# Two feed-forward stages without GpSimd, adapters as stacked fp32r products, and ternary size passes spread over three stages

**Profiler page.** How to read it: one execution, slowest core, us unless ns; L and a number is a source line. 1 busy time by engine, 2 the same in 40 slices (tenths; PEclk the granted TensorE clock), 3 DMA queues, 4 the chain that set the end, 5 groups by cost and what they waited for, 6 DMA issues and landing times.

```text
span 536.4 us, 8677 instructions; the slowest of 8 cores (527.6 to 536.4 us)
## 1 busy us (share of the span) xinstructions
PE 493.0 (92%) x3235; PEld 402.8 (75%) x3235; DVE 351.5 (66%) x654; ACT 322.3 (60%) x552; POOL 310.7 (58%) x157
## 2 busy tenths in 40 slices
PE   7878788999799986998899999999999999998993
PEld 7877665777576885998878888978888888645871
DVE  1599824331446676897997768778868877844444
ACT  1212121443445777999898879687877886725443
POOL 0756650644556315888988779679777974720000
PEclk9889899999899998999999999999999999998998
DMA  7486975499999427675458864865587654483000
GB/s 208 144 251 180 297 223 171 123 242 237 283 295 283 143 71 227 169 227 160 141 182 266 244 221 149 289 239 147 211 271 201 205 187 153 159 284 108 2 2 20
DMA packets 32266, 102.10 MB, mean 190 GB/s; under 512 B 3136, under 2 KB 3392, under 8 KB 32192
## 3 DMA queue, kind: packets, MB, share of 16 engines
q1 hardware_dynamic: 20928, 75.65, 41.5%
q10 hardware_dynamic: 11296, 25.89, 20.3%
HBM read 101.27 MB, written 0.26 MB: 189 GB/s over the span
## 4 chain that ended last, share of the span: by engine, by line
PE 47%; DMA 16%; DVE 15%; ACT 9%; POOL 8%; issue 4%; ACTq 0%; POOLq 0%; DVEq 0%; SPq 0%
PE bank L80 8%; PE bank L82 7%; PE bank L81 7%; PE bank L1201 7%; DMA raw_ring<-w_x 5%; DMA stream<-w_D 5%; POOL w_lo L349 5%; PE bank L1181 4%; DMA raw_ring<-w_A 3%; PE bank L1100 2%; DMA raw_ring<-w_tay 2%; PE bank L1177 2%; PE bank L1023 2%; PE bank L1167 2%; DVE w_hi L413 2%
## 5 line engine op out<-in xcount | busy, mean ns | idle before, releaser
L349 POOL TENSOR_TENSOR w_lo<-raw_ring,w_hi 128x1024 fp32r<-128x1024 f32 (+1 forms) x97 | 238.6, 2475 | 151.6 <-DVE w_hi L413 91.6
L80 PE MATMUL bank<-x_turned_hi,w_hi 128*128 128x256 f32 x436 | 128.0, 294 | 5.2 <-DVE x_turned_lo L425 5.2
L81 PE MATMUL bank<-x_turned_lo,w_hi 128*128 128x256 f32 x436 | 124.7, 286 | 0.0
L82 PE MATMUL bank<-x_turned_hi,w_lo 128*128 128x256 f32 x436 | 124.4, 285 | 0.0
L562 DVE SCALAR_TENSOR_TENSOR x_conv_and_silu<-bank,par,x_conv_and_silu 128x255 f32<-128x255 f32 (+2 forms) x192 | 77.5, 471 | 24.7 <-ACT x_conv_and_silu L848 24.7
L80 PEld LDWEIGHTS bank<-x_turned_hi,w_hi 128*128 128x128 f32 x436 | 84.9, 195 | 10.7 <-DVE x_turned_lo L425 5.8
L81 PEld LDWEIGHTS bank<-x_turned_lo,w_hi 128*128 128x128 f32 x436 | 85.0, 195 | 1.3 <-issue 0.2
L82 PEld LDWEIGHTS bank<-x_turned_hi,w_lo 128*128 128x128 f32 x436 | 84.8, 195 | 0.0
L751 ACT ACTIVATE w_hi<-raw_ring 128x1024 fp32r<-128x1024 f32 x60 | 61.4, 1050 | 7.3 <-DMA raw_ring<-w_x 7.3
L1201 PE MATMUL bank<-whole_ring,y_turned 128*128 128x512 f32 x128 | 57.6, 595 | 0.2 <-DMA whole_ring<-w_out 0.2
L525 DVE SCALAR_TENSOR_TENSOR ternary<-stream,thr,above 128x1024 fp8e4<-128x1024 f32 x24 | 33.3, 1389 | 27.2 <-ACT above L785 27.2
(11 more groups left out here) (161 smaller groups left out, 947.5 us busy)
## 6 DMA issues: line engine op xcount, KB each, us to landing
stream<-w_D ACTq DMA_DIRECT2D x48, 512.0 KB, 6.5
raw_ring<-w_x SPq DMA_DIRECT2D x32, 512.0 KB, 5.4
raw_ring<-w_gate SPq DMA_DIRECT2D x32, 512.0 KB, 6.1
whole_ring<-w_out SPq DMA_DIRECT2D x32, 512.0 KB, 6.4
raw_ring<-w_B SPq DMA_DIRECT2D x17, 512.0 KB, 7.3
raw_ring<-w_A SPq DMA_DIRECT2D x15, 512.0 KB, 7.3
whole_ring<-w_bc SPq DMA_DIRECT2D x8, 512.0 KB, 6.1
whole_ring<-w_fuse SPq DMA_DIRECT2D x4, 512.0 KB, 9.9
```

The source lines that it names most:

```text
L80: pe.matmul(out, lh, rh, start=start, stop=False)
L81: pe.matmul(out, lh, rl, start=False, stop=False)
L82: return pe.matmul(out, ll, rh, start=False, stop=stop)
L349: g.tensor_tensor(split_tile(w_lo, *n), wtile(*n), f32(split_tile(w_hi, *n)), ALU.subtract)\
```

**Old kernel.**

- time, median of 3 runs: 542.2 us
- profiled execution: 538.34 us, slowest core's span 536.4 us
- TensorE busy: 493.0 us (92%)
- TensorE weight loads: 402.8 us (75%)
- VectorE: 351.5 us (66%)
- ScalarE: 322.3 us (60%)
- GpSimd: 310.7 us (58%)
- moved by DMA: 102.10 MB, mean 190 GB/s
- mean granted clock of the 8 cores: 0.972 to 0.984

**Computes.**

```python
def reference(...):                          # x: (4, 256, 512)
    x = layernorm(x + taylor(x) + ffn_A(x))  # stage A: hidden 1248, plus a Taylor mixer
    x = layernorm(x + ffn_B(x))              # stage B: hidden 1376, adapters of rank 16
    x = layernorm(x + mamba2(x))             # stage C: 128 heads of 64, conv, scan, gate
    x = layernorm(x + ternary_ffn(x))        # stage D: hidden 2048, ternary weights
    return x

def lora_linear(x, w, a, b):                 # each of w1, w3, w2 of ffn_B
    return x @ w.T + 2.0 * (x @ a.T) @ b.T
def ffn_B(x):
    g = silu(lora_linear(x, w1, A1, B1)) * lora_linear(x, w3, A3, B3)
    return lora_linear(g, w2, A2, B2)
def bitlinear(x, w, scale):                  # gate, up and down of ternary_ffn
    thr = mean(abs(w)) * 0.7                 # of the whole matrix
    return x @ (sign(w) * (abs(w) > thr) * scale).T
```

**Modification.** In stages A and B VectorE makes the low parts too, right behind the high part; GpSimd starts with the tiles of C. The product `hid` is written over the up half of its PSUM bank instead of to SBUF, and the bank is free when both its parts are read. The adapters of B are split like the weights and stacked three times along the contraction or the output rows (96 rows instead of 32), so that one fp32r product takes the place of an fp32 one (two for the one on `hid`). Of the size passes 6 stand in A, 8 in B and 10 in C; the two thresholds are made in C, in halves 3 and 9. The ternary passes begin in half 3: 13 beside C, 5 behind it, 6 in D. Below is the core of the diff (the same renamings elsewhere are left out).

```diff
+L3 = 3 * LR
...
-        SIZED_A = 2
-        LATE_QUANT, D_QUANT = S13 + 1, S13 + 6
+        SIZED_A, SIZED_B = 6, 8
+        SIZED_C = (2, 1, 1, 1, 1, 1, 1, 1, 1)
+        FIRST_QUANT, D_QUANT = 3, S13 + 2
+        TOTAL_13, TOTAL_2 = 3, 9
...
+        def hidden_of(m):
+
+            return gu_bank(m)[:, N:2 * N]
...
+        uses = [("size", i) for i in range(SIZED_A + SIZED_B)]
+        for q in range(HALVES + 3):
+            uses += [("size", i) for i in sizes_beside(q)] + [("quant", i) for i in quant_beside(q)]
+        uses += [("quant", i) for i in range(D_QUANT, STREAMED)]
+        use_at = {use: k for k, use in enumerate(uses)}
...
         @block.gpsimd
...
-            first = nth["x", 2]
-            for k in range(1, first):
-                low(k)
+            g.wait_ge(S.split_lo, nth["x", 2])
...
         @block.vector
...
+            def split_upto(k):
 
                 while split[0] <= k:
                     n = split_order[split[0]]
-                    wait_split(v, split[0])
-                    v.tensor_copy(split_tile(w_hi, *n), wtile(*n)).then_inc(S.split_hi, 1)
-                    split[0] += 1
+                    high()
+                    v.wait_ge(S.split_hi, split[0])
+                    v.tensor_tensor(split_tile(w_lo, *n), wtile(*n), f32(split_tile(w_hi, *n)), ALU.subtract)\
+                     .then_inc(S.split_lo, 1)
+
+            def lora_low_parts():
+                v.wait_ge(S.lora_hi, 1)
+                v.tensor_tensor(lora_right[2 * LR:L3, :], lora_raw[2 * LR:L3, :], f32(lora_right[2 * LR:L3, :]), ALU.subtract)\
+                 .then_inc(S.lora_lo, 1)
+                v.wait_ge(S.lora_hi, 2)
+                v.tensor_tensor(a2_split[:, :, :, 1, :], a2_raw.unsqueeze(2).broadcast_to([P, B_TILES, 3, RANK]),
+                                f32(a2_split[:, :, :, 0, :]), ALU.subtract).then_inc(S.lora_lo, 1)
...
+            def feed_forward(kind, base, tiles, end, aside):
+                for n in range(tiles):
+                    at = nth[kind + "13", n] + SPLIT_RING
+                    split_upto(min(at - 1, end))
+                    hidden(base + n)
+                    hidden_low(base + n)
+                    split_upto(min(at, end))
+                    next(aside, None)
...
             def hidden(m):
                 v.wait_ge(S.silu_done, m + 1)
-                if m >= 4:
-                    wait_down(v, m - 4)
-                v.tensor_tensor(hid[:, m % 4, :], gu_bank(m)[:, N:2 * N], gated[:, m % 4, :], ALU.mult)\
-                 .then_inc(S.hid_done, 1)
+                v.tensor_tensor(hidden_of(m), hidden_of(m), gated[:, m % 4, :], ALU.mult).then_inc(S.hid_done, 1)
...
         @block.scalar
...
+            def load_after(kind, done):
+                if len(done):
+                    load_upto(use_at[kind, done[-1]] + STREAM)
...
+            a.wait_ge(S.lora_in, 16 * 10)
+            a.activation(lora_right[0:L3, :], lora_raw, ACT.Copy).then_inc(S.lora_hi, 1)
+            a.activation(a2_split[:, :, :, 0, :], a2_raw.unsqueeze(2).broadcast_to([P, B_TILES, 3, RANK]), ACT.Copy)\
+             .then_inc(S.lora_hi, 1)
...
                 if q < HALVES:
+                    for i in sizes_beside(q):
+                        sizes(i)
+                        load_after("size", [i])
                     for i in quant_beside(q):
                         sign(i)
...
                 if D_QUANT + p < STREAMED:
                     sign(D_QUANT + p)
+                    load_after("quant", [D_QUANT + p])
...
         @block.tensor
...
                 if m >= 4:
-                    pe.wait_ge(S.hid_done, m - 3)
+                    pe.wait_ge(S.hid_ready, m - 3)
...
-                        pe.matmul(to, right, low[:, :], start=False, stop=True)
+                        pe.matmul(to, right, low[0:L3, :], start=False, stop=True)
...
                 if kind == "B":
-                    mm = pe.matmul(bank[6][0:LR, 0:N], lora_left[:, LR * (KT + n):LR * (KT + n + 1)], hid[:, m % 4, :],
-                                   start=n == 0, stop=n == tiles - 1)
+                    left = a2_split[:, n, :, :, :].rearrange("p a b r -> p (a b r)")
+                    for half in (hid_hi, hid_lo):
+                        mm = pe.matmul(bank[6][0:L3, 0:N], left, half[:, m % 4, :], start=n == 0 and half is hid_hi,
+                                       stop=n == tiles - 1 and half is hid_lo)
```

More of the change, by code:

```diff
@@ L159, in program @@
         lora_left = sb("lora_left", [P, (KT + B_TILES) * LR])
+        a2_raw = lora_left[:, KT * LR:].rearrange("p (n r) -> p n r", r=LR)[:, :, 0:RANK]
         convs = sb("x_conv_and_silu", [P, 4 * UPH * N])
-        lora_right = convs[0:LR, 0:2 * B_TILES * P + D]
+        lora_raw = convs[0:L3, 0:2 * B_TILES * P + D]
         bca, bcs = sb("bc_conv", [P, N + P]), sb("bc_silu", [P, 2, N + P])
-        low, low2 = (bcs[0:LR, i, 0:N] for i in range(2))
         ones = sb("ones", [P, P])
@@ L187, in program @@
         totals, thr = sb("abs_total", [P, 3]), sb("thr", [P, 3])
+        with ExitStack() as early:
+            lora_right, a2_split, low, low2 = (early.enter_context(nc.sbuf_tensor(n, shape, F32R)) for n, shape in (
+                ("lora_right", [P, 2 * B_TILES * P + D]), ("lora_a2", [P, B_TILES, 3, 2, RANK]), ("low", [P, N]),
+                ("low2", [P, N])))
+            lora_a = early.enter_context(nc.sbuf_tensor("lora_a", [P, KT, 3, LR], F32))
         q13, q2 = sb("ternary13", [P, D_TILES, W], FP8), sb("ternary2", [P, D_TILES, D], FP8)
@@ L262, in gu_bank, with total_of @@
             return bank[2 + m % 4]
+        PARTS_13, PARTS_2 = slice(0, 2), slice(2, 3)
+        def total_of(part):
+            return bank[3][:, D - 4 + part.start:D - 4 + part.stop]
         def threshold_of(i):
             return i % 2 if i < S13 else 2
+        def hidden_of(m):
+            return gu_bank(m)[:, N:2 * N]
         def x_cols(h):
@@ L287, in abs_beside, with sizes_beside @@
                 return range(SIZED_A * m // A_TILES, SIZED_A * (m + 1) // A_TILES)
-            return range(*(SIZED_A + (STREAMED - SIZED_A) * (n - A_TILES) // B_TILES for n in (m, m + 1)))
+            return range(*(SIZED_A + SIZED_B * (n - A_TILES) // B_TILES for n in (m, m + 1)))
+        def sizes_beside(q):
+            done = SIZED_A + SIZED_B + sum(SIZED_C[:q])
+            return range(done, done + (SIZED_C[q] if q < len(SIZED_C) else 0))
         def quant_beside(q):
+            done = HALVES - FIRST_QUANT
             if q < HALVES:
-                return range(LATE_QUANT * q // HALVES, LATE_QUANT * (q + 1) // HALVES)
-            return {HALVES: range(LATE_QUANT, LATE_QUANT + 1), HALVES + 1: range(LATE_QUANT + 1, LATE_QUANT + 2),
-                    HALVES + 2: range(LATE_QUANT + 2, D_QUANT)}[q]
+                return range(max(q - FIRST_QUANT, 0), max(q + 1 - FIRST_QUANT, 0))
+            return {HALVES: range(done, done + 1), HALVES + 1: range(done + 1, done + 2),
+                    HALVES + 2: range(done + 2, D_QUANT)}[q]
+        uses = [("size", i) for i in range(SIZED_A + SIZED_B)]
[3 more added lines that the diff above has]
+        use_at = {use: k for k, use in enumerate(uses)}
         def split_beside(q):
@@ L315, in _ @@
                     sp.dma_start(lora_left[:, :], dram["lora_left"]).then_inc(S.lora_in, 16)
-                    sp.dma_start(lora_right[:, :], dram["lora_right"]).then_inc(S.lora_in, 16)
+                    for r in range(3):
+                        sp.dma_start(lora_raw[LR * r:LR * (r + 1), 0:2 * B_TILES * P], dram["lora_right"][:, 0:2 * B_TILES * P])\
+                          .then_inc(S.lora_in, 16)
+                    for r in range(6):
+                        sp.dma_start(lora_raw[RANK * r:RANK * (r + 1), 2 * B_TILES * P:], dram["lora_right"][0:RANK, 2 * B_TILES * P:])\
+                          .then_inc(S.lora_in, 16)
             sp.wait_ge(S.scaled, 4)
@@ L406, in _, with high, low_parts @@
             split = [0]
-            def high_upto(k):
+            def high():
+                n = split_order[split[0]]
+                wait_split(v, split[0])
+                v.tensor_copy(split_tile(w_hi, *n), wtile(*n)).then_inc(S.split_hi, 1)
+                split[0] += 1
+            def split_upto(k):
                 while split[0] <= k:
                     n = split_order[split[0]]
-                    wait_split(v, split[0])
-                    v.tensor_copy(split_tile(w_hi, *n), wtile(*n)).then_inc(S.split_hi, 1)
-                    split[0] += 1
+                    high()
[9 more added lines that the diff above has]
+                                f32(a2_split[:, :, :, 0, :]), ALU.subtract).then_inc(S.lora_lo, 1)
+            def low_parts(to, hi, ready):
+                v.wait_ge(hi, 1)
+                v.scalar_tensor_tensor(out=to[LR:2 * LR, :], in0=bank[6][LR:2 * LR, 0:N], scalar=LORA_SCALE,
```

(108 more changed lines are left out.)

8 lines of the change are left out of this document (3 added, 5 removed).

**Effect.** Change in run time: +2.3%.

The changed kernel takes 553.6 us (median of 4 runs, 551.11 to 561.31) beside 541.32 us for the kernel before: 1.023 of it, 95% interval 1.017 to 1.030. It is slower; 530 us was forecast. The profiled execution (561.31 us) was one in which four cores that share a die ran slower and at a lower clock than the other four, so where the runs further down disagree with a stage length of it, theirs is used.

The account below looks back on a forecast made before the run. It took VectorE and the low parts to bound the first feed-forward, ScalarE's stream wait plus fp32 adapter products the second, TensorE most of the state-space stage; -4 - 18 + 2 + 9 = -11 us gave 530 us, range 518 to 542.

Parts of the forecast that it names:

- the loss in this stage: State-space stage: ten size passes of 1.05 us moved in, its first 80 us hanging on ScalarE, GpSimd and DMA; 2 us lost.
- a loss of 9 us: Last stage: four more ternary tiles lengthen the alternating ScalarE and VectorE period of 3.5 us; 9 us lost.
- as forecast (1.8): Last stage: the sign and part of the VectorE pass lengthen the period by 1.8 us.
- 0.7 us a tile: Last stage, first three tiles: ScalarE also waits for the pass before issuing the next load, 0.7 us.
- A gain of 4 us: First feed-forward stage: GpSimd's low parts and the stretching of VectorE go, low parts move to VectorE; 4 us gained.
- 11 from the adapters: Second feed-forward stage: 33 fp32 adapter products of 0.45 to 0.6 us become some 44 of about 0.12; 11 us off TensorE.
- 7 from the size passes: Second feed-forward stage: fourteen fewer size passes end most of ScalarE's idle time waiting for their stream; 7 us gained.
- a way to a slower kernel: Both feed-forward stages: VectorE, alone with all splits, becomes the limit, returning nearly all gain; 547 us; slower by over 0.5%: 0.11.

**Why the prediction was wrong.**

**The main cause: a tiny sum that TensorE waits for, twice.** The change moved ten size passes into the state-space stage, and with them the two thresholds, whose total is a product on TensorE placed in halves 3 and 9 directly behind the sum on VectorE. TensorE runs ahead of VectorE there. On one core it stood 4.6 us in half 3 and 5.2 us in half 9 for a sum of 0.15 us that was queued behind 5.2 and 9.5 us of other VectorE work, and then ran at a granted clock of 0.50 to 0.85 in stretches of 4 us, so that the stops cost 7.0 and 7.5 us (mean of the 8 cores). With only the sums and totals moved so that each total is made one half behind its sum, both costs vanished to the tenth of a microsecond, and the kernel went from 1.023 to 0.998 of the time before. The prediction put the loss in this stage at 2 us; it was 18.1: 14.5 for the two stops and 3.6 for the rest. It counted the work of the passes (which was indeed nearly free) and overlooked that the wait for their result had moved from half 0 to places where TensorE sets the pace. This is the step that failed.

The clock is read from the trace: 1.00 before the second stop, 0.50 in the four microseconds that hold its end, 0.77 in the next four, then 1.00 again. 0.50 is the lower of the clock's two levels, 1.2 of 2.4 GHz; the products right behind the stop took 4.4 us where the same ones take 2.6 elsewhere. The Trainium skill, page "TensorE: Matmul & The Clock Gate", section "What's actually happening", has the same two states, 1.2 GHz as the default and 2.4 GHz under activity; by that rule a stop that brings the default back costs more than its length, and the trace agrees with 7.5 us for a stop of 5.2.

**The last stage: mechanism right, size too small.** Forecast was a loss of 9 us for four more ternary passes in the serial chain of ScalarE and VectorE; it was 12.0. The last three of the six tiles took 5.2 us each, 1.7 more than a tile without a pass, as forecast (1.8). The first three took 6.4 to 6.8 us, since ScalarE waits for VectorE's pass before it can issue the next load. That was put at 0.7 us a tile; it added 1.2 to 1.6. On the core read here the six tiles account for 10.9 us; what the last 1 us or so is was not looked into. With two passes in the last stage again it took 38.0 us.

**The first feed-forward stage: right on the engines, blind to the stream.** A gain of 4 us was forecast; the stage became 0.5 to 1.2 us slower in the three runs that leave it as changed (2.0 in the profiled execution of the changed kernel). With 2 size passes in it as before and the rest of the change kept, it fell from 76.9 to 72.3 us, so taking GpSimd out (together with `hid` in its bank, which was not tried apart) was worth the 4 us. The four more size passes that the change put into that stage cost 5.1 to 5.8 us. The term for them was left out of the sum. Part of it is the stream on the DMA engines: VectorE waited for the stage's weights for 8.8 to 10.5 us with 6 passes and 6.9 us with 2 (mean of the 8 cores). It is not the adapters' larger load, which both kernels have. The rest was not separated; ScalarE's own time for the passes is a candidate.

That GpSimd and VectorE hold each other up was read rightly: a 128x256 multiply in SBUF fell from 2613 to 419 ns once GpSimd was idle. The Trainium skill, page "SBUF — State Buffer", section "SBUF: two separate sides", describes an exclusive lock on a shared port pair that a VectorE instruction with two SBUF inputs and a GpSimd instruction contend for; the trace agrees.

**The second feed-forward stage: the sum right by luck, the split into terms wrong.** Forecast were 18 us, 11 from the adapters and 7 from the size passes; measured were 17.3. But the terms do not add. With the old schedule of size passes and the rest of the change the stage took 76.8 us; with the size passes spread but GpSimd and the fp32 adapters kept, 77.3; before, 78.1; with both, 60.8. Two limits lay on top of each other.

The first was TensorE with its fp32 adapter products. In the kernel before it was idle for 1.9 us of the stage on six of the eight cores, and these took exactly the 77.3 us of the kernel with the spreading alone. The forecast took 7 us from ScalarE's wait for the stream, 17.2 us on a core that took 82.5 us for the stage; on one of the six, ScalarE waited 9.7 us for it, and this cost nothing. The adapter term was too small: two of a tile's three products stood as a pair that cost 1.25 us, and the one on `hid` cost about 0.75 where 0.45 to 0.6 was assumed, so 2.0 us per tile; stacked in fp32r they cost four steps of 0.12 us. Over 11 tiles that is a saving of 17 us, not 11, the whole of what the stage gained once the stream was out of its way.

The second was the stream, for which ScalarE waited ahead of the silu. It lay just under the first: with the adapters stacked and 22 size passes in the stage the cores took 73.5 to 81.0 us, with TensorE idle for 11.1.

So the changed kernel had 17 us in hand and paid 31 to 32 for it (14.5 for the two stops, 12.0 in the last stage, 3.6 in the rest of the state-space stage, 1 to 2 ahead of the second feed-forward stage). With each total made one half behind its sum and the four passes late in the state-space stage it took 528.64 us, 0.980 of the time before, which is about where the forecast of 530 us lay; but the kernel as changed is not that kernel.

The forecast also named a way to a slower kernel: VectorE as the new limit of both feed-forward stages, 547 us. Its sum is off, since its own terms (nearly all of 22 us returned, 9 and 3 lost) make over 550. The measured 553.6 us is near that by luck: the second feed-forward stage kept its gain, and TensorE was idle for only 2.3 us in it.

**What to carry to other kernels.**

When a reduction is moved, ask first where its result is consumed, and put the consumer on the leading engine one stage behind the producer: here a sum of 0.15 us, made twice, cost 14.5 us by its place alone. Work with slack around it should go where the leading engine is another one (four passes cost 12 us in a serial chain and about 1 us in a stage bound by TensorE). The wait of an engine is a cost only where the engine that sets the pace waits with it: before the change one core's ScalarE waited 9.7 us for the stream in a stage that TensorE alone made 77.3 us long. Two limits of nearly the same length hide each other: neither half of the change gained more than 1.3 us in the stage where both together gained 17.3, so neither a run with one half nor a sum of separate gains tells what the pair will do.

**What the runs showed of the hardware.**

A single fp32 product between fp32r products costs more on TensorE than its own columns: with 128x256 operands at full clock the product on `hid` took about 0.75 us (with the size passes spread but the fp32 adapters kept, 1.10 us from the fp32r product ahead of it to the second one behind it, less a step of 0.12 and, for 512 columns, one of 0.23), where an fp32r product of the same width took 0.12 us, a factor of six. Two fp32 products in a row took 1.25 us.

A stop of TensorE costs more than its length: on one core stops of 4.6 and 5.2 us cost 6.8 and 7.5 us. On the eight cores the two stops together were 8.4 to 10.5 us long, and cost 14.5 us in the mean.
